# Layer 0 attention: opposite TensorE order in odd positions, and VectorE's copy of turned tiles ahead of its masks

## The edit

In even steps PE keeps its order: scores, turns, product. In odd steps it does product, turns, scores. `score` and `turn` hold the old bodies unchanged. DVE's copy of turned tiles (odd steps only) moves from behind the masks of the step to ahead of them; the copy of ACC and the reciprocal stay where they were, at the start of the step. ACT, GpSimd, the queues, the waits and the buffers are as before.

```diff
@@ vector(dve)
+            u = n - TURNED
+            if 0 <= u < POSITIONS and shared(u):
+                ...
+                dve.wait_ge(turn_done, 2 * u + 2)
+                V.tensor_copy(turned[k % 2][:, FULL + 1:TURNS, i * P:(i + 1) * P], turns[:, FULL + 1:TURNS, :]).then_inc(dve_copied, 1)
             if n < POSITIONS:
                 ...masks of position n...
-            u = n - TURNED
-            if 0 <= u < POSITIONS and shared(u):
-                ...the same copy...
@@ tensor(pe)
+        def score(n):
+            ...
+        def turn(u):
+            ...
         for n in range(POSITIONS + LAST + 1):
-            if n < POSITIONS:
-                ...scores of n...
-            u = n - TURNED
-            if 0 <= u < POSITIONS:
-                ...turns of u...
+            if n % 2 == 0 and n < POSITIONS:
+                score(n)
+            if n % 2 == 0 and 0 <= n - TURNED < POSITIONS:
+                turn(n - TURNED)
             if n >= WEIGH and (n - WEIGH) // Q < CHUNKS:
                 weigh((n - WEIGH) // Q, (n - WEIGH) % Q)
+            if n % 2 == 1 and 0 <= n - TURNED < POSITIONS:
+                turn(n - TURNED)
+            if n % 2 == 1 and n < POSITIONS:
+                score(n)
```

More of the change, by code:

```diff
@@ L937, in vector @@
                 V.tensor_scalar(prob[u % TLAG][:, 1, :], prob[u % TLAG][:, 1, :], recip[:, u % TLAG, 1:2], None, ALU.mult).then_inc(dve_scaled, 1)
+            u = n - TURNED
+            if 0 <= u < POSITIONS and shared(u):
+                k, i = u // Q, u % Q
+                if i == 0 and k >= 2:
+                    dve.wait_ge(weighed, (k - 1) * BLK)
+                dve.wait_ge(turn_done, 2 * u + 2)
+                V.tensor_copy(turned[k % 2][:, FULL + 1:TURNS, i * P:(i + 1) * P], turns[:, FULL + 1:TURNS, :]).then_inc(dve_copied, 1)
             if n < POSITIONS:
@@ L970, in weigh @@
             mm.then_inc(weighed, 1)
-        for n in range(POSITIONS + LAST + 1):
-            if n < POSITIONS:
[L974 to L986, removed]
-            u = n - TURNED
-            if 0 <= u < POSITIONS:
[L989 to L1002, removed]
@@ new lines, in score @@
+        def score(n):
+            g, t = n // PAIR_POS, n % PAIR_POS
+            o = qk[g % 2]
+            if t == 0:
+                pe.wait_ge(qk_loaded[g % 2], (g // 2 + 1) * 4 * DMA)
+            if n >= 2:
+                pe.wait_ge(mask_done, (n - 1) * G0)
+            cols = slice(t * P, (t + 1) * P)
+            for a, b, first, last in ((o.qh, o.kh, True, False), (o.ql, o.kh, False, False), (o.qh, o.kl, False, True)):
+                for h in range(G0):
+                    rows = slice(h * DK0, (h + 1) * DK0)
+                    mm = T.matmul(psum[:, SCORE + n % 2 * G0 + h, 0:PACKED_KEYS], a[rows, cols], b[rows, :], start=first, stop=last)
+                    if last:
+                        mm.then_inc(score_done, 1)
@@ new lines, in turn @@
+        def turn(u):
+            pe.wait_ge(pool_scaled, u + 1)
+            if u >= 1:
+                pe.wait_ge(act_copied, u)
+            both = prob[u % TLAG].rearrange("p h n -> p (h n)")
+            for b in range(FULL):
+                T.transpose(turns[:, b, :], both[:, b * P:(b + 1) * P], c.ident[:])
+            pe.wait_ge(dve_scaled, u + 1)
+            T.transpose(turns[0:G0 * TAIL, FULL, :], both[:, FULL * P:FULL * P + G0 * TAIL], c.ident[:]).then_inc(turn_done, 1)
+            if u >= 1:
+                pe.wait_ge(dve_copied, dve_copies(u))
+            for b in range(FULL):
+                at = PACKED_KEYS + TAIL + b * P
+                mm = T.transpose(turns[:, FULL + 1 + b, :], both[:, at:at + P], c.ident[:])
+            mm.then_inc(turn_done, 1)
```

## The program it belongs to

```python
scores = jnp.einsum('bhsd,bhtd->bhst', q, k) * scale
scores = jnp.where(attn_mask[:, None, :, :], -1000000000.0, scores)
attn = jax.nn.softmax(scores, axis=-1)
ctx = jnp.einsum('bhst,bhtd->bhsd', attn, v)
```

## The kernel as it stood

| what | value |
|---|---|
| median of three runs | 1682.12 us (1680.18 to 1685.11) |
| the profiled execution's own time | 1680.37 us |
| its span | 1678.6 us |
| scores of the changed stage (L984), first and last start | 151.2 to 470.1 us |
| 400 to 450 us: PE busy | 50.00 of 50 us, granted clock 1.00 |
| 400 to 450 us: DVE, ACT, POOL busy | 38.55, 39.14, 30.66 us |

### Profiler output for the unedited kernel

One profiled execution on the slowest core, in us unless ns is written; L12 is line 12 of the kernel. 1 busy time (PEld: TensorE's weight loads), 2 busy tenths in 40 slices (PEclk: granted clock), 3 DMA queues, 4 the chain that ended last, 5 costly groups with the idle time before them and its releaser, 6 DMA issues. The chain is left out here.

```text
span 1678.6 us, 30366 instructions
## 1 busy us (share of the span) xinstructions
PE 1464.1 (87%) x9956; PEld 720.4 (43%) x9957; DVE 1133.0 (67%) x2659; ACT 907.7 (54%) x1897; POOL 462.6 (28%) x402
## 2 busy tenths in 40 slices
PE   7986999999979459997464999999999999839998
PEld 3433444444448336665230233333333334527776
DVE  8615777777735546665687999999999993611111
ACT  4543777777720023332120699999999997212221
POOL 7632666665622623333412000000000000221111
PEclk9987999999989779999685799999999999859999
DMA  6354222227336211110522000010000000523441
GB/s 213 107 189 148 87 87 87 87 87 214 79 127 236 73 56 57 55 52 25 194 79 60 14 26 14 14 26 13 15 25 14 25 2 2 187 94 120 136 143 48
DMA packets 104938, 139.18 MB, mean 83 GB/s; under 512 B 16976, under 2 KB 83415, under 8 KB 104415
## 3 DMA queue, kind: packets, MB, share of 16 engines
q1 hardware_dynamic: 98398, 123.58, 23.6%
q0 software_dynamic: 6400, 13.83, 2.4%
HBM read 81.42 MB, written 60.47 MB: 85 GB/s over the span
## 5 line engine op out<-in xcount | busy, mean ns | idle before, releaser
L2300 ACT ACTIVATE prob<-psum 128x512 f32<-128x512 f32 (+1 forms) x832 | 445.8, 595 | 93.6 <-PE psum L2424 81.6
L2338 DVE TENSOR_REDUCE mx<-psum 128x2 f32<-128x802 f32 x512 | 470.3, 987 | 20.4 <-PE psum L2408 19.5
L2438 PE MATMUL psum<-prob,big 128*32 128x256 f32 (+1 forms) x3328 | 266.3, 392 | 4.6 <-ACT accs L2294 4.6
L901 POOL TENSOR_SCALAR attention_room<-attention_room 128x416 f32<-128x416 f32 x128 | 200.2, 1564 | 172.9 <-DVE attention_room L935 172.9
L2408 PE MATMUL psum<-k,q 48*128 48x401 f16 x1024 | 183.9, 355 | 29.6 <-DVE mx L2338 15.4
L944 DVE CUSTOM_DVE_ANT_0 mask_area<-psum,mask_area 128x416 f32<-128x416 f32 x256 | 140.6, 587 | 52.0 <-PE psum L984 52.0
L911 ACT ACTIVATE attention_room<-mask_area,attention_room 128x416 f32<-128x416 f32 x256 | 162.1, 636 | 22.4 <-DVE attention_room L944 22.4
L2424 PE MATMUL psum<-q,k 49*128 49x512 f16 (+1 forms) x832 | 167.2, 387 | 0.0
L2381 POOL TENSOR_TENSOR rstd<-var,mhalf 128x1 f32<-128x1 f32 x8 | 5.1, 638 | 525.7 <-DVE var L1428 525.7
L969 PE MATMUL psum<-mask_area,attention_room 128*64 128x512 f32 (+1 forms) x512 | 137.4, 616 | 1.0 <-DVE big L929 1.0
L920 ACT COPY mask_area<-psum 128x512 f32<-128x512 f32 (+1 forms) x128 | 95.4, 746 | 68.5 <-PE psum L1001 61.9
(11 more groups left out here) (278 smaller groups left out, 2099.6 us busy)
## 6 DMA issues: line engine op xcount, KB each, us to landing
xbuf_d<-zeros SPq DMA_DIRECT2D x8, 2064.0 KB, 10.4
big<-in_w SPq DMA_DIRECT2D x16, 1024.0 KB, 9.3
w<-in_w SPq DMA_DIRECT2D x2, 4096.0 KB, 23.6
xbuf_d<-zeros SPq DMA_DIRECT2D x1, 6168.0 KB, 32.1
rows<-xbuf_d SPq DMA_DIRECT2D x8, 771.0 KB, 4.9
rows<-xbuf_d SPq DMA_DIRECT2D x40, 129.0 KB, 2.1
k<-k_d SPq DMA_DIRECT2D x32, 150.1 KB, 3.1
qh_d<-high SPq DMA_DIRECT2D x32, 128.0 KB, 1.8
```

Of the source, the lines that this page charges most:

```text
L901: nc.gpsimd.tensor_scalar(prob[u % TLAG][:, 0, :], prob[u % TLAG][:, 0, :], recip[:, u % TLAG, 0:1], None, ALU.mult).then_inc(pool_scaled, 1)
L2300: nc.scalar.activation(prob[0:n_keys, i % NP, :], psum[0:n_keys, SCORE + i % SCORE_PLACES, :], ACT.Exp, scale=DK1 ** -0.5).then_inc(exp_do ...
L2338: V.tensor_reduce(out, psum[:, place(n):place(n) + G0, 0:MAX_BLOCK], AX.X, ALU.max).then_inc(max_free, 1)
L2438: mm = T.matmul(psum[s * VW:(s + 1) * VW, ACC, cols], vS[0:n_keys, t, h * VW:(h + 1) * VW], prob[0:n_keys, (n * SUB + s) % NP, cols], star ...
```

## Timing with the edit

The edit cost 1.7% of the run time.

| | before | after |
|---|---|---|
| median | 1683.12 us | 1711.64 us |
| ratio, with its 95% interval | 1 | 1.0169 (1.0151 to 1.0187) |
| the profiled execution's own time, its span | 1680.37, 1678.6 us | 1710.82, 1709.1 us |
| scores of the stage, first to last start | 151.2 to 470.1 us | 152.4 to 500.5 us |
| 400 to 450 us: PE, DVE, ACT, POOL busy | 50.00, 38.55, 39.14, 30.66 us | 45.49, 35.84, 35.70, 28.34 us |

The kernel became 1.7% slower, as forecast (1707 us, range 1688 to 1728). The stage grew by 29 us; PE, which showed no idle time from 400 to 450 us before, now idles 4.5 us in those 50, at a granted clock of 1.00 in both kernels.

What follows compares the result with a forecast made beforehand. The prediction took PE to bound the stage at 2.55 us a step; 1682 us, plus 30 for block 0's stalls on the ACC copy, minus 6 for joined like work, gave about 1707 us, range 1688 to 1728.

Steps and rivals of the forecast that it cites:

- What bounds the stage: Whole stage: PE sets the pace at 2.55 us a step; DVE, ACT and POOL have idle time in every step.
- The main cause: Join of block 3 and the next chunk's block 0: PE waits for DVE's ACC copy, about 30 us in all.
- The size of the stall: Odd scores to block 0: 4.17 us by DVE's list, 3.20 for PE alone; stall about 0.97 us, 31 times.
- What the stall is made of: DVE's list at the chunk boundary: the ACC copy stands behind the masks of two positions, 1.11 us for each two masks.
- The gain of joining like work: Gaps between unlike work on PE: each pair of steps loses two, 0.1 us a pair, 0.2 a chunk, 6 us in all.
- The strongest way to faster: Four joins a chunk save 0.3 us each, stall only 0.8: 31 x 0.4 us won, 1670 us; faster given 0.07.
- DVE's moved copy: DVE's list, odd steps: the earlier copy of turned tiles fits the new order and earns nothing by itself.

## Review

### Why the prediction was right

**What bounds the stage.** The prediction read PE as the pacemaker, 2.55 us a step, with spare time on the other engines. That held: with the opposite order kept only in the steps without block 0 the kernel took 0.9971 of the time before, as PE got through a chunk in 9.97 us instead of 10.23.

**The main cause.** The prediction said that every second pair of products is block 3 of one chunk and block 0 of the next, and that block 0 must wait there for DVE's copy of the one accumulator bank ACC, which scores and turns had covered until then. That is the cause, shown from two sides. That join alone, put into the kernel before with nothing else changed, gave a ratio of 1.0189, no less loss than the whole change (1.0169). And a second accumulator bank in the changed kernel, which removes this one wait, brought it from 1.0169 to 1.0031. The Trainium skill, Perfetto Trace Analysis, section Matmuls, says that independent groups of matmuls should rotate through PSUM banks, so that the evacuation of one overlaps the next. The runs agree, with 1.4% for that wait alone. Before the change a second bank would have had nothing to win there: the copy was over 0.74 us before block 0.

**The size of the stall.** From the odd position's scores to block 0 the prediction added up 4.17 us of DVE's list; the trace shows 4.27: 0.73 until the first mask, 1.03 for two masks, 0.55 for reciprocal and scaling, 1.02 for the next masks, 0.69 for the copy, 0.25 from its end to block 0. The sum came close because its errors partly cancel. The signal was taken as 0.05 and is 0.25. Reciprocal, scaling and copy were taken as 1.16 and are 1.24. The masks were taken as 1.11 a position, which counts the tail of the last one although the next instruction starts under it. The pair of steps with blocks 3 and 0 takes 6.20 us; 6.08 were predicted, and it was 5.11 before.

**What the stall is made of.** The prediction put the copy's lateness down to the masks of two positions ahead of it in DVE's list. They stand there, but they add little. In the kernel before with only block 0 put right behind block 3, DVE was idle when block 3 was done, and block 0 still started 2.07 us after block 3; in the changed kernel it is 2.20. So the chain product, copy, product is nearly the whole distance, and an empty list on DVE would win back about 0.13 us a chunk, an estimate from these two distances. The prediction added up only the list; that the other chain comes out so close to it is luck.

**The gain of joining like work.** This term was mis-sized and put in the wrong place. The prediction took off 0.1 us for each pair of steps. The pair with blocks 1 and 2, which nothing disturbs, saves 0.25 (4.86 against 5.11): two scores up to the turns take 1.16 us instead of 1.28, two products 1.87 instead of 2.02. The pair with blocks 3 and 0 saves nothing that counts, since the wait for the copy and not PE sets when its block 0 starts. Per chunk 0.25 stands against the 0.2 that was taken off, so the sum survived: 1.09 - 0.25 = 0.84 us, at 31 chunk boundaries 26 us, and 28.5 were measured. Most of the rest was missing from the sum: while the stage fills, ahead of its first block 3, it loses 1.9 us. The strongest way to faster that the prediction named, four joins at 0.3 us and a stall of 0.8, was wrong in both numbers.

**DVE's moved copy.** The prediction said that it fits the new order and earns nothing by itself. It fits, and the new order depends on it: with DVE's old order under PE's new one the kernel took 1.059 of the time before, since each second set of turns follows after only two scores and needs that copy. "Nothing" was too little for what it saves inside the change: 1.42 us a chunk (12.48 against 11.06), or 44 of the 72 us by which that kernel was slower than the changed one. The other 28 came in chunks with a lower clock.

**What the prediction did not see.** ACT's copy of the last turned tile is a second wait at the same place. With a second accumulator bank alone block 0 still starts 1.50 us after block 3 instead of some 0.9 to 1.0, and ACT's copy is what releases it. With the second bank, all products one step later and the copy of ACC two steps later, neither wait is left: 0.9946 of the time before.

### What to carry to other kernels

Before like work is put side by side on the engine that sets the pace, look at what the unlike work between had been covering: a buffer's evacuation, a copy, an in-order list on another engine. The price is the longer of two chains: the evacuating engine's list with all that stands ahead of the evacuation, and the last producer, the evacuation and the way back, which no free place in the list shortens (2.07 us of 2.20 here). A second PSUM bank breaks the second chain; here an idle bank and products and copy moved by a step or two turned a loss of 1.7% into a gain of 0.5%. And a copy that is moved out of one wait can land ahead of another consumer's input: with the bank and the products moved, but the copy of ACC one step earlier, ahead of a reciprocal that POOL waited for, nothing was gained (1.0004).

### What the runs showed of the hardware

PE counted as busy for 50.00 of 50 us in the kernel before, and yet two joined scores saved 0.12 us and two joined products 0.15: the gaps lie under the modelled ends. The Trainium skill, Perfetto Trace Analysis, section Tensor Engine Instruction, says that the profiler estimates a matmul's end from its size. That fits, and starts are what to subtract. With all products one step later, blocks 2 and 3 stood side by side; block 3 uses 32 rows of the array where block 2 uses 128, and that join saved nothing (2.02 us); why was not tested.

From the end of DVE's copy to the start of the matmul that waits for it, 0.25 us went by in the changed kernel (409.67 to 409.92), and 0.26 in the kernel before with only block 0 put right behind block 3. It is no fixed price of a signal to PE: with the second bank alone block 0 started 0.05 us after ACT's copy (405.86 to 405.91), and with DVE's part undone the turns started 0.06 us after DVE's copy of turned tiles (406.27 to 406.33). What makes the difference was not tested.

With DVE's old order under PE's new one, PE idled more, and its granted clock fell in parts of the stage, which no other run showed in mid-stage. Busy time by window of that run (columns: us, then busy time and count of PE, PEld, DVE, ACT and POOL, granted clock, DMA share, GB/s), and two products in its timeline:

```profile
312.00:316.00 4.00, 2.44 (x12) 0.88 (x12) 3.55 (x12) 3.40 (x9) 2.23 (x2) 0.89 1.10 341
316.00:320.00 4.00, 4.00 (x24) 1.81 (x20) 0.46 (x1) 0.58 (x1) 0.90 (x1) 0.69 0.56 167
320.00:324.00 4.00, 3.44 (x21) 1.63 (x20) 3.16 (x13) 3.52 (x9) 2.71 (x2) 1.00 0.00 0
```

```profile
315.43 1.97 PE L969 MATMUL psum<-mask_area,attention_room 128*64 128x512 f32 x4 [1.00 <-DVE big L929]
...
408.88 1.08 PE L969 MATMUL psum<-mask_area,attention_room 128*64 128x512 f32 x4 [1.00 <-DVE big L929]
```

The same block 0 after the same 1.00 us of idling took 1.97 us at 315.43, near the lower level of 1.2 GHz, and 1.08 at 408.88, at 2.4 GHz. So the drop comes in some chunks and not in others; what decides it stayed open. It accounts for the 29 us by which that run exceeded its expectation: from 193.40 to 528.30 us, 15 chunks of 25 took 13.87 to 14.09 us at a mean granted clock of 0.88, the other ten 12.47 or 12.48 at 1.00. That is 23 us more in 25 chunks, and about 28 in 31.
